# A transformer block's first phase rewritten: weights centered instead of tokens, key norms moved into the exponential, and a 512-column second product in the experts

## The chip, the cores and the metric

The kernel runs on one core of one Trainium2 chip. The time is the device time in microseconds (us) of one launch. Runs of the kernel before: 1815.79, 1815.71 and 1814.53 us, median 1815.71.

## The reference, cut to what matters

The input is one image of 256 channels and 64 x 64 = 4096 positions (tokens).

```python
x = x + conv(_ln_c(x))             # _ln_c: over the channels of a token, eps 1e-6
#   qkv = w_qkv @ x; 8 heads of 32 channels
#   q, k divided by max(norm over the head's channels, 1e-12)
#   attn = softmax(q k^T * temperature[head]); out = w_proj @ (attn v)
t = tokens(x)
t = t + ffn(_ln_t(t))              # 8 experts, the best 2 of each token:
#   w_e * (gelu(t @ W1[e] + b1[e]) @ W2[e] + b2[e]); W1 256 x 1024, W2 1024 x 256
```

All of it is float32. The kernel gets near float32 from a TensorE format that keeps fewer bits (fp32r) by splitting operands into a high and a low part and summing three products: high by high, low by high, high by low.

## The kernel before, in words

The program is three stages after one another, each a block with its own five instruction streams; a barrier stands between them. An engine works through its stream in order.

**First phase, `qkv_phase`.** Eight blocks of 512 tokens. For a block, SP loads x by channels (`x_blk`). TensorE multiplies it by a constant matrix (`means`, L227), which gives each token's mean in all partitions; VectorE subtracts it (`x_cen`, L378); ScalarE copies the result to its high part (L299), VectorE subtracts that for the low part (L384). ScalarE squares `x_cen` (L305) and TensorE sums the squares (`variances`, L234). Then TensorE projects in pairs of 128-token tiles, tokens in the partitions of the result: queries and keys together, 512 columns, six matmuls a tile (`qk`, L258), and values, 256 columns, six a tile (`v`, L267). ScalarE squares queries and keys (L320), VectorE sums by head (L417), ScalarE takes roots (L331), VectorE makes the factors (L435 to L446) and scales queries and keys (`hat`, L453). TensorE turns them so that channels stand in the partitions (`turn`, L245), ScalarE and VectorE split them (L311, L407), and SP stores the parts to DRAM (`qk_parts`, L185), and for head 0 straight into the score operands (`q_rows`, `k_rows`, L188). The phase ends when all stores have landed. GpSimd sets two constant rows at the start (L212, L214): the score operands have 128 rows, three times 32 of the three products, and in the last 32 a row of ones against a row with the shift of the exponent.

**Attention.** 8 heads by 2 halves of the queries make 16 passes; a pass has 32 steps, one for each tile of 128 keys, over 2048 queries. A step is two units of 1024 queries. For a unit TensorE makes two score matmuls of 512 columns (L571) into one of three PSUM buffers (`NS = 3`), and ScalarE writes `probs = exp(scores)` (L663). For a step TensorE makes four products with the values in 32-column strips (L583), and VectorE adds the step's probabilities to a running sum (L698), which TensorE multiplies by ones three times a pass for the denominators (L603). The order on TensorE is written out by hand, three steps a round:

```python
scores(unit); scores(unit + 1); scores(unit + 2)
products(step - 1)
scores(unit + 3); scores(unit + 4); scores(unit + 5)
products(step); products(step + 1)
```

Scores of a unit wait for the exponential of the unit three before it, whose buffer they take. After the ten rounds of a pass come two short turns of two units and one step each. The denominators follow the products of key tiles 14, 25 and 2 (of the next pass), two sets of transposes follow tiles 5 and 8 (L611, L618), and ScalarE copies sums and denominators out once a pass (L651, L655).

**Between and experts.** The projection, the second norm and the routing follow. Then 37 tiles of 256 tokens go through their expert: for a tile 48 matmuls of 256 columns for the hidden layer (L1414), Gelu with a bias read per partition (L1463), the split, and 48 matmuls of 256 columns for the second product (L1426). VectorE adds the bias (L1524), which frees the PSUM buffer, and weights the rows (L1528); GpSimd gathers and scatters rows.

Of the kernel before, what the change touches and what calls it, by code (L numbers as in the profile page):

```python
# [6 lines left out]
F32 = mybir.dt.float32  # L7
# [46 lines left out]
def qkv_phase(nc, x, w_qkv_t, temperature, qk_dram, shift_dram, v_sb, k_rows, q_rows):  # L54

    x_blocks = x.rearrange("(c p) t -> p c t", p=P)
    w_view = w_qkv_t.rearrange("(c p) o -> p c o", p=P)
    TS = TB // P
    STEP = 2
    Q = TS // STEP
    ST = STEP * P
    QK = 2 * C
    NH = 2 * HEADS  # L70
    HIGH, LOW = 0, 1
    CHUNK_TERMS = [(c, parts) for c in range(CC) for parts in ((HIGH, HIGH), (HIGH, LOW), (LOW, HIGH))]
    ROW_PARTS = [(HIGH, LOW, HIGH), (HIGH, HIGH, LOW)]
    STORES = 2 * CC + 2 * len(ROW_PARTS[0])
    with ExitStack() as ctx:
        sb, ps, sem = allocators(nc, ctx)
        w_qkv = sb("w_qkv", [P, CC, 3 * C], F32)
        w_parts = sb("w_parts", [P, 2, CC, 3 * C], F32R)
        mean_ones = sb("mean_ones", [P, P], F32)
        eps_c = sb("eps_c", [P, 1], F32)  # L80
        temp_row = sb("temp_row", [P, NH], F32)
        temp_col = sb("temp_col", [HEADS, 1], F32)
        temp_neg = sb("temp_neg", [HEADS, 1], F32)
        temp_abs = sb("temp_abs", [HEADS, 1], F32)
        shift_col = sb("shift_col", [HEADS, 1], F32)
        shift_zero = sb("shift_zero", [HEADS, TB], F32)
        shift_rows = sb("shift_rows", [HEADS, TB], F32R)
        x_blk = sb("x_blk", [P, 2, CC, TB], F32)
        x_cen = sb("x_cen", [P, CC, TB], F32)
        x_parts = sb("x_parts", [P, 2, 2, CC, TB], F32R)  # L90
        x_sq = sb("x_sq", [P, CC, TB], F32)
        std = sb("std", [P, TS], F32)
        rstd = sb("rstd", [P, TS], F32)
        rstd_temp = sb("rstd_temp", [P, TS, NH], F32)
        sq = sb("sq", [P, STEP * QK], F32)
        sum_sq = sb("sum_sq", [P, STEP * NH], F32)
        root = sb("root", [P, STEP * NH], F32)
        norm = sb("norm", [P, STEP * NH], F32)
        guarded = sb("guarded", [P, STEP * NH], F32)
        rnorm = sb("rnorm", [P, STEP * NH], F32)  # L100
        factor = sb("factor", [P, STEP * NH], F32)
        hat = sb("hat", [P, Q, STEP, QK], F32)
        parts = sb("parts", [P, 2, 2, CC, 2, TB], F32R)
        ps_stat = ps("ps_stat", [P, TB], F32)
        ps_qk = ps("ps_qk", [P, Q, STEP, QK], F32)
        ps_v = ps("ps_v", [P, STEP, C], F32)
        ps_turn = ps("ps_turn", [P, 2, CC, ST], F32)
        w_loaded = sem("w_loaded")
        x_even_loaded = sem("x_even_loaded")
        x_odd_loaded = sem("x_odd_loaded")  # L110
        temp_loaded = sem("temp_loaded")
        consts_set = sem("consts_set")
        ident_set = sem("ident0_set")
        rows_set = sem("rows_set")
        shift_step = sem("shift_step")
        shift_stored = sem("shift_stored")
        shift_loaded = sem("shift_loaded")
        mean_ready = sem("mean_ready")
        w_high_ready = sem("w_high_ready")
        w_low_ready = sem("w_low_ready")  # L120
        cen_ready = sem("cen_ready")
        x_high_ready = sem("x_high_ready")
        x_low_ready = sem("x_low_ready")
        xsq_ready = sem("xsq_ready")
        var_ready = sem("var_ready")
        std_ready = sem("std_ready")
        rstd_ready = sem("rstd_ready")
        rstd_temp_ready = sem("rstd_temp_ready")
        qk_ready = sem("qk_ready")
        sq_ready = sem("sq_ready")  # L130
        sum_ready = sem("sum_ready")
        root_ready = sem("root_ready")
        norm_ready = sem("norm_ready")
        guard_ready = sem("guard_ready")
        rnorm_ready = sem("rnorm_ready")
        factor_ready = sem("factor_ready")
        hat_ready = sem("hat_ready")
        turned = sem("turned")
        high_ready = sem("high_ready")
        low_ready = sem("low_ready")  # L140
        v_ready = sem("v_ready")
        v_copied = sem("v_copied")
        even_stored = sem("even_stored")
        odd_stored = sem("odd_stored")
        ident = sb("ident0", [P, P], F32)
        block = ctx.enter_context(nc.Block())

        x_loaded = [x_even_loaded, x_odd_loaded]
        stored = [even_stored, odd_stored]

        def over_blocks(loop, project):
            project(0, 0, first=True)
            with loop(0, NB // 2 - 1) as i:
                project(i, 1)
                project(i + 1, 0)
            project(NB // 2 - 1, 1, last=True)

        @block.sync  # L160
        def _(sp):
            for buffer_stored in stored:
                sp.sem_inc(buffer_stored, START)
            sp.dma_start(x_blk[:, 0], x_blocks[:, :, 0:TB]).then_inc(x_loaded[0], DMA)
            sp.dma_start(w_qkv[:], w_view).then_inc(w_loaded, DMA)
            sp.dma_start(x_blk[:, 1], x_blocks[:, :, TB:2 * TB]).then_inc(x_loaded[1], DMA)
            sp.dma_start(temp_col[:], temperature).then_inc(temp_loaded, DMA)
            sp.dma_start(temp_row[:, 0:HEADS], temperature.rearrange("h a -> a h").to_broadcast([P, HEADS])
                         ).then_inc(temp_loaded, DMA)
            sp.wait_ge(shift_step, 4)  # L170
            sp.wait_ge(rows_set, 2)
            for n in range(NB):
                sp.dma_start(shift_dram[:, n * TB:(n + 1) * TB].bitcast(F32), shift_rows[:].bitcast(F32)
                             ).then_inc(shift_stored, DMA)
                sp.dma_start(q_rows[3 * D:3 * D + 1, 0, n * TB:(n + 1) * TB].bitcast(F32),
                             shift_rows[0:1].bitcast(F32)).then_inc(shift_loaded, DMA)

            def store(i, u):
                tokens = bass.ds((2 * i + u) * TB, TB)
                for kind, rows in enumerate((q_rows, k_rows)):  # L180

                    sp.wait_ge(low_ready, START + 2 * Q * (2 * i + u) + 2 * (Q - 1) + kind + 1)
                    for c in range(CC):
                        dst = qk_dram[kind, :, c * P:(c + 1) * P, tokens]
                        sp.dma_start(dst.rearrange("s p t -> p s t").bitcast(F32),  # L185
                                     parts[:, u, kind, c].bitcast(F32)).then_inc(stored[u], DMA)
                    for r, part in enumerate(ROW_PARTS[kind]):
                        sp.dma_start(rows[r * D:(r + 1) * D, 0, tokens].bitcast(F32),  # L188
                                     parts[0:D, u, kind, 0, part].bitcast(F32)).then_inc(stored[u], DMA)

            with sp.Fori(0, NB // 2 - 1) as i:
                for u in range(2):
                    sp.wait_ge(cen_ready, 2 * i + u + 1)
                    sp.dma_start(x_blk[:, u], x_blocks[:, :, bass.ds((2 * i + u + 2) * TB, TB)]
                                 ).then_inc(x_loaded[u], DMA)
                    store(i, u)
            for u in range(2):
                store(NB // 2 - 1, u)
            for buffer_stored in stored:
                sp.wait_ge(buffer_stored, START + DMA * STORES * NB // 2)  # L200
            sp.wait_ge(shift_stored, DMA * NB)
            sp.wait_ge(shift_loaded, DMA * NB)

        @block.gpsimd
        def _(pool):
            nc.gpsimd.memset(ident[:], 0.0).then_inc(ident_set, 1)
            pool.wait_ge(ident_set, 1)
            nc.gpsimd.affine_select(out=ident[:], in_=ident[:], compare_op=ALU.not_equal, fill=1.0, base=0,
                                    pattern=[[-1, P]], channel_multiplier=1).then_inc(ident_set, 1)

            pool.wait_ge(ident_set, 2)
            nc.gpsimd.memset(q_rows[3 * D:, :].bitcast(F32), 0.0).then_inc(rows_set, 1)  # L212
            pool.wait_ge(rows_set, 1)
            nc.gpsimd.memset(k_rows[3 * D:, :].bitcast(F32), 1.0).then_inc(rows_set, 1)  # L214

        @block.tensor
        def _(pe):
            pe.sem_inc(var_ready, START)
            pe.sem_inc(turned, START)
            pe.wait_ge(consts_set, 1)  # L220

            def means(i, u):
                b = 2 * i + u
                pe.wait_ge(x_loaded[u], DMA * (i + 1))
                pe.wait_ge(std_ready, START + b)
                for c in range(CC):
                    mm = nc.tensor.matmul(ps_stat[:], mean_ones[:], x_blk[:, u, c], start=c == 0, stop=c == CC - 1)  # L227
                mm.then_inc(mean_ready, 1)
# [1374 lines left out]
```

## Time and profile before

| | |
|---|---|
| runs shown, median | 1815.71 us |
| profiled execution, its own time | 1817.66 us |
| its span, first to last instruction | 1815.8 us |
| PE busy, share of the span | 96% |
| VectorE (DVE) | 81% |
| ScalarE (ACT) | 74% |
| GpSimd (POOL) | 13% |
| mean granted TensorE clock | 0.977 |

The shares are means over stages with different limits: the first phase takes the first 142 us, attention 1110 us, the middle some 105 us, the experts the last 459 us. A busy PE is not a PE at its peak, since matmuls overlap and their ends are modelled; PEld is TensorE's weight loader, which works beside it.

### The profile page before, as it was taken

To read this page: it belongs to the slowest core of one execution; us is meant where nothing else is said; L and a number is where in the kernel's file an instruction comes from. 1 tells how busy PE (TensorE), PEld (TensorE's weight loads), DVE (VectorE), ACT (ScalarE), POOL (GpSimd) and SP (SyncE) were. 2 spreads that over 40 slices of the span, in tenths; PEclk is the share of its full clock that TensorE was granted. 3 is DMA by queue.
4 is the path that set the end of the run, shared out by engine and by line. 5 is a ranking of instruction groups with operands and counts; after the bars stand their busy time and mean duration, and the time that the engine had idled before them with its cause. 6 is when DMAs were issued, how large, how long until landed. Compare 5 with 4: busy or idle time off the path is not lost. (4 is left out here: it accounts for less than half of the span.)

```text
span 1815.8 us, 30457 instructions
## 1 busy us (share of the span) xinstructions
PE 1744.0 (96%) x11420; PEld 1076.0 (59%) x11421; DVE 1464.8 (81%) x1315; ACT 1346.9 (74%) x1812; POOL 238.2 (13%) x242
## 2 busy tenths in 40 slices
PE   7978999999999999999999999999859999999997
PEld 5863444444444444444444444445759999999997
DVE  5877999999999999999999999999765555455543
ACT  4547889888888888888888898895246665655543
POOL 3000000000000000000000000000004454445544
PEclk9998999999999999999999999999859999999998
DMA  2663002002002002002002002003414433344223
GB/s 98 215 212 96 4 1 64 7 1 63 8 1 62 10 1 60 11 1 59 12 1 58 13 1 83 1 1 117 162 46 98 91 68 82 70 93 93 44 44 42
DMA packets 59742, 99.56 MB, mean 55 GB/s; under 512 B 11061, under 2 KB 41525, under 8 KB 58165
## 3 DMA queue, kind: packets, MB, share of 16 engines
q1 hardware_dynamic: 45244, 78.21, 14.8%
q0 software_dynamic: 14400, 20.01, 6.7%
q8 instruction: 65, 1.06, 0.3%
q14 instruction: 33, 0.27, 0.1%
HBM read 59.75 MB, written 35.29 MB: 52 GB/s over the span
## 5 line engine op out<-in xcount | busy, mean ns | idle before, releaser
L663 ACT ACTIVATE probs<-psum 128x1024 f32<-128x1024 f32 x1024 | 967.7, 1036 | 129.7 <-PE psum L571 123.9
L698 DVE TENSOR_TENSOR group_sum<-group_sum,probs 128x2048 f32<-128x2048 f32 x416 | 953.4, 2292 | 41.9 <-ACT probs L663 1.4
L571 PE MATMUL psum<-q_rows,k_rows 128*128 128x512 f32 x2048 | 594.8, 418 | 11.0 <-POOL ident L923 11.0
L571 PEld LDWEIGHTS psum<-q_rows,k_rows 128*128 128x128 f32 x2048 | 350.8, 188 | 372.4 <-ACT probs L663 302.6
L583 PE MATMUL psum<-probs,v_tokens 128*32 128x512 f32 x4096 | 513.0, 601 | 0.0
L1463 ACT ACTIVATE h_raw<-ps_h,b_cur 128x256 f32<-128x256 f32 x296 | 122.3, 464 | 159.5 <-PE ps_h L1414 157.3
L583 PEld LDWEIGHTS psum<-probs,v_tokens 128*32 128x32 f32 x4096 | 98.7, 108 | 223.0 <-issue 169.4
L1513 DVE TENSOR_TENSOR h_parts<-h_raw,h_parts 128x512 fp32r<-128x512 f32 x148 | 102.3, 692 | 133.6 <-ACT h_parts L1468 133.5
L926 POOL MEMSET dump_zero<- 128x512 f32 x1 | 0.5, 530 | 970.4 <-PE psum L571 970.4
L1368 POOL DMA_INDIRECT out<-y,s_cols x74 | 119.7, 1618 | 61.7 <-DVE y L1528 35.6
L1414 PE MATMUL ps_h<-xt_parts,w_first 128*128 128x256 f32 x960 | 120.7, 285 | 1.9 <-DVE xt_parts L1500 1.5
L1414 PEld LDWEIGHTS ps_h<-xt_parts,w_first 128*128 128x128 f32 x960 | 118.4, 191 | 2.7 <-issue 2.7
L1426 PE MATMUL ps_y<-w_first,h_parts 128*128 128x256 f32 x960 | 118.2, 282 | 0.0
L1426 PEld LDWEIGHTS ps_y<-w_first,h_parts 128*128 128x128 f32 x960 | 114.5, 188 | 0.0
L698 DVE TENSOR_TENSOR group_sum<-probs 128x2048 f32<-128x2048 f32 x48 | 109.6, 2283 | 5.6 <-ACT probs L663 5.6
L1414 PE MATMUL ps_h<-xt_parts,w_parts 128*128 128x256 f32 x816 | 100.7, 282 | 0.0
L1426 PE MATMUL ps_y<-w_parts,h_parts 128*128 128x256 f32 x816 | 100.7, 282 | 0.0
L1468 ACT ACTIVATE h_parts<-h_raw 128x512 fp32r<-128x512 f32 x148 | 93.6, 632 | 7.6
L1414 PEld LDWEIGHTS ps_h<-xt_parts,w_parts 128*128 128x128 f32 x816 | 99.1, 188 | 0.0
L1426 PEld LDWEIGHTS ps_y<-w_parts,h_parts 128*128 128x128 f32 x816 | 97.5, 188 | 0.0
L1524 DVE TENSOR_TENSOR y_bias<-ps_y,b_all 128x512 f32<-128x512 f32 x37 | 25.5, 690 | 82.4 <-PE ps_y L1426 82.4
L1346 POOL DMA_INDIRECT x_slots<-tok,g_cols x74 | 75.8, 1024 | 42.3 <-POOL g_cols L1354 30.7
(172 smaller groups left out, 1036.6 us busy)
## 6 DMA issues: line engine op xcount, KB each, us to landing
qk_parts<-parts SPq DMA_DIRECT2D x32, 512.0 KB, 3.4
w_raw<-W SPq DMA_DIRECT2D x16, 1024.0 KB, 5.6
k_rows<-qk_parts SPq DMA_DIRECT2D x21, 512.0 KB
q_rows<-qk_parts SPq DMA_DIRECT2D x7, 1024.0 KB
x_blk<-x SPq DMA_DIRECT2D x8, 512.0 KB, 3.7
x_blk<-x_rows SPq DMA_DIRECT2D x8, 512.0 KB, 5.5
out<-x_res SPq DMA_DIRECT2D x8, 512.0 KB, 3.2
tok<-x_tok SPq DMA_DIRECT2D x8, 512.0 KB, 3.4
```

Source lines behind the costliest of these rows:

```text
L571: mm = nc.tensor.matmul(ps_s[:, unit % NS, j * TB:(j + 1) * TB], k_rows[:, h % 2, kt * P:(kt + 1) * P], q_rows[:, h % 2, q0:q0 + TB], star ...
L583: mm = nc.tensor.matmul(ps_o[j * D:(j + 1) * D, :], v_sb[:, kt, h * D:(h + 1) * D], probs[:, m % NP, j * TB:(j + 1) * TB], start=kt == 0, ...
L663: nc.scalar.activation(probs[:, m % NP, half * HQ:(half + 1) * HQ], ps_s[:, unit % NS], ACT.Exp).then_inc(exp_done, 1)
L698: nc.vector.tensor_tensor(group_sum[:, (NG * n + g) % 2], first, probs[:, m % NP], ALU.add).then_inc(add_done, 1)
L1346: nc.gpsimd.indirect_dma_start(out=x_slots[:, c], out_offset=None, in_=tok_dram[:, :], in_offset=bass.IndirectOffsetOnAxis(ap=columns[:, c ...
L1368: nc.gpsimd.indirect_dma_start(out=acc_dram[:, :], out_offset=bass.IndirectOffsetOnAxis(ap=s_cols[:, c:c + 1], axis=0), in_=y[:, c], in_of ...
L1414: mm = nc.tensor.matmul(ps_h[:, jb, k], w1[u][:, a, c, j * P:(j + 1) * P], xt[:, b, c], start=n == 0, stop=n == CC * len(TERMS) - 1)
L1426: mm = nc.tensor.matmul(ps_y[:, s], h[:, a, j, s * P:(s + 1) * P], w2[u][:, b, j], start=j == 0 and n == 0 and s == 0, stop=j == HJ - 1 an ...
L1463: last = nc.scalar.activation(h_raw[:, jb % 2, k], ps_h[:, jb, k], ACT.Gelu, bias=b1_cur[:, u, j:j + 1])
L1468: nc.scalar.activation(h[:, HIGH, jb * PAIR:(jb + 1) * PAIR], h_raw[:, jb % 2], ACT.Copy).then_inc(h_high, 1)
L1513: nc.vector.tensor_tensor(h[:, LOW, jb * PAIR:(jb + 1) * PAIR], h_raw[:, jb % 2], h[:, HIGH, jb * PAIR:(jb + 1) * PAIR].bitcast(F32), ALU. ...
L1524: nc.vector.tensor_tensor(y_bias[:], ps_y[:], b2_all[:, bass.ds(e, 1)].to_broadcast([P, CH, C]), ALU.add).then_inc(bias_added, 1)
```

## The change

First phase. The mean over the channels is taken out of the weights once (`w_cen`), so x itself is split: ScalarE makes the high part, GpSimd now makes the low part, 128 x 1024 a block. A second load of x, by tokens (`x_pos`), feeds VectorE's batch-norm statistics, which replace the two statistics products on TensorE. Keys are projected with channels in the partitions, two outputs of 512 tokens, so they need no turn and are not normed: their squares are summed by a small product (`key_sums`), and the factor, inverse norm times inverse deviation, is kept in `factors`, tokens in partitions. Queries and values are projected together, 512 columns. Queries are normed and turned as before. At the end only the row stores are waited for; the others are waited for later, by SP and once by VectorE.

Attention. The exponential reads two values per partition, `factors` as its scale and `shift` as its bias; the score operands have 96 rows.

Experts. Of the three products of 256 columns, the two with the high part of h become one of 512 columns, whose halves VectorE adds with one instruction more.

```diff
@@ qkv_phase, gpsimd
+            for b in range(NB):
+                pool.wait_ge(x_high, b + 1)
+                nc.gpsimd.tensor_tensor(x_parts[:, b % 2, LOW], x_blk[:, b % 2],
+                                        x_parts[:, b % 2, HIGH].bitcast(F32), ALU.subtract).then_inc(x_low, 1)
@@ qkv_phase, tensor
+            def keys(b):
+                pe.wait_ge(x_low, b + 1)
...
+                for o in range(CC):
...
+                            mm = nc.tensor.matmul(ps_k[:, o], w_parts[:, wa, c, o * P:(o + 1) * P],
+                                                  x_parts[:, b % 2, xa, c], start=n == 0, stop=n == 2 * len(TERMS) - 1)
...
+            for b in range(NB):
+                keys(b)
+                queries_values(b, 0)
...
+                key_sums(b)
+                if b > 0:
+                    turn(PAIRS * b - 1)
+                queries_values(b, 1)
+                turn(PAIRS * b)
+            turn(PAIRS * NB - 1)
@@ qkv_phase, scalar
+            def keys(b):
+                act.wait_ge(k_ready, b + 1)
...
+                nc.scalar.activation(k_sq[:], ps_k[:], ACT.Square).then_inc(k_squared, 1)
...
+                nc.scalar.activation(k_parts[:, b % 2, :, HIGH], ps_k[:], ACT.Copy).then_inc(k_high, 1)
+            def pair(b, p):
...
+                nc.scalar.activation(sq[:], ps_qv[:, n % 2, :, 0:C], ACT.Square).then_inc(q_squared, 1)
+                act.wait_ge(rstd_done, b + 1)
+                for s in range(STEP):
...
+                act.wait_ge(k_summed, b + 1)
...
+                nc.scalar.activation(root[:, :, HEADS:], ps_n[:, p * STEP:(p + 1) * STEP], ACT.Sqrt)
+                act.wait_ge(q_summed, n + 1)
+                nc.scalar.activation(root[:, :, 0:HEADS], sum_sq[:], ACT.Sqrt).then_inc(root_done, 1)
...
+            split_x(0)
+            split_w(0, K_COLS)
+            split_w(1, QV_COLS)
...
+            deviation(0)
+            for b in range(NB):
+                keys(b)
+                pair(b, 0)
+                if b > 0:
+                    split_q(PAIRS * b - 1)
+                if b + 1 < NB:
+                    split_x(b + 1)
+                    deviation(b + 1)
+                pair(b, 1)
+                split_q(PAIRS * b)
+            split_q(PAIRS * NB - 1)
@@ qkv_phase, vector
+            center_w(0, ps_mean_k, K_COLS)
+            low_w(0, K_COLS)
+            center_w(1, ps_mean_qv, QV_COLS)
+            low_w(1, QV_COLS)
+            statistics(0)
+            aggregate(0)
@@ attention
-    LOADS = 6 * DMA
+    LOADS = 5 * DMA
+    SCORE_ROWS = 3 * D
...
-                                      k_rows[:, h % 2, kt * P:(kt + 1) * P], q_rows[:, h % 2, q0:q0 + TB],
+                                      k_rows[0:SCORE_ROWS, h % 2, kt * P:(kt + 1) * P],
+                                      q_rows[0:SCORE_ROWS, h % 2, q0:q0 + TB],
...
-            nc.scalar.activation(probs[:, m % NP, half * HQ:(half + 1) * HQ], ps_s[:, unit % NS],
-                                 ACT.Exp).then_inc(exp_done, 1)
+            h = m // STEPS
+            nc.scalar.activation(probs[:, m % NP, half * HQ:(half + 1) * HQ], ps_s[:, unit % NS], ACT.Exp,
+                                 bias=shift[:, h:h + 1], scale=factors[:, m % KT, HEADS + h:HEADS + h + 1]
+                                 ).then_inc(exp_done, 1)
@@ expert_phase, tensor and vector
-                        for n, (a, b) in enumerate(TERMS):
-
-                            mm = nc.tensor.matmul(ps_y[:, s], h[:, a, j, s * P:(s + 1) * P], w2[u][:, b, j],
...
+                        nc.tensor.matmul(ps_y[:, s, HIGH], h[:, LOW, j, rows], w2[u][:, HIGH, j],
+                                         start=j == 0, stop=False, skip_group_check=True)
+                        mm = nc.tensor.matmul(ps_y[:, s], h[:, HIGH, j, rows], w2[u][:, :, j],
+                                              start=False, stop=j == HJ - 1, skip_group_check=True)
...
+                nc.vector.tensor_tensor(y_sum[:], y_bias[:], ps_y[:, :, LOW], ALU.add).then_inc(y_summed, 1)
```

## Rows read from the trace of the kernel before

**Rows 1.** Two stages: length, busy PE, PEld, DVE, ACT, POOL, then PEclk, DMA share, GB/s.
```profile
0.00:142.00 142.00, 115.54 (x672) 95.47 (x674) 97.54 (x172) 70.57 (x125) 15.03 (x10) 0.95 0.52 177
142.00:1252.00 1110.00, 1109.98 (x6634) 473.17 (x6636) 1063.22 (x492) 980.27 (x1055) 0.53 (x1) 1.00 0.10 24
```

**Rows 2.** Groups by line, 300 to 1200 us: busy, mean ns, idle before, releaser.
```profile
L663 ACT ACTIVATE probs<-psum 128x1024 f32<-128x1024 f32 x831 | 785.8, 1036 | 104.7 <-PE psum L571 99.8 <-DVE group_sum L698 3.9
...
L571 PEld LDWEIGHTS psum<-q_rows,k_rows 128*128 128x128 f32 x1664 | 284.1, 188 | 292.3 <-ACT probs L663 244.5 <-issue 5.9
```

**Rows 3.** ACT's timeline, two rounds: start, length, idle before in brackets.
```profile
604.15 5.61 ACT L663 ACTIVATE probs<-psum 128x1024 f32<-128x1024 f32 x6 [0.67 <-PE psum L571]
610.43 5.61 ACT L663 ACTIVATE probs<-psum 128x1024 f32<-128x1024 f32 x6 [0.68 <-PE psum L571]
```

**Rows 4.** PE's timeline in the first of these rounds.
```profile
603.30 1.66 PE L571 MATMUL psum<-q_rows,k_rows 128*128 128x512 f32 x6
...
605.89 1.91 PE L571 MATMUL psum<-q_rows,k_rows 128*128 128x512 f32 x6
607.73 1.92 PE L583 MATMUL psum<-probs,v_tokens 128*32 128x512 f32 x16
```

**Rows 5.** PE's timeline of one pass: where five of its rounds begin.
```profile
702.89 1.65 PE L571 MATMUL psum<-q_rows,k_rows 128*128 128x512 f32 x6
...
709.79 1.65 PE L571 MATMUL psum<-q_rows,k_rows 128*128 128x512 f32 x6
...
716.20 1.65 PE L571 MATMUL psum<-q_rows,k_rows 128*128 128x512 f32 x6
...
748.35 1.65 PE L571 MATMUL psum<-q_rows,k_rows 128*128 128x512 f32 x6
...
755.49 1.66 PE L571 MATMUL psum<-q_rows,k_rows 128*128 128x512 f32 x6
```

**Rows 6.** ACT's groups by line, without and with an operand read per partition.
```profile
L1463 ACT ACTIVATE h_raw<-ps_h,b_cur 128x256 f32<-128x256 f32 x296 | 122.3, 464 | 159.5 <-PE ps_h L1414 157.3 <-DVE h_parts L1513 1.9
...
L311 ACT ACTIVATE parts<-ps_turn 128x512 fp32r<-128x512 f32 x32 | 17.4, 597 | 3.9 <-PE ps_turn L245 3.9
...
L338 ACT ACTIVATE v_tokens<-ps_v,rstd 128x256 f32 x24 | 10.1, 480 | 2.5 <-PE ps_v L267 2.5
```

**Rows 7.** PE's timeline in the first phase.
```profile
60.20 1.84 PE L234 MATMUL ps_stat<-mean_ones,x_sq 128*128 128x1 f32 x16
...
71.74 2.96 PE L258 MATMUL ps_qk<-w_parts,x_parts 128*128 128x512 f32 x12
...
74.54 1.84 PE L234 MATMUL ps_stat<-mean_ones,x_sq 128*128 128x1 f32 x16
...
116.37 1.84 PE L234 MATMUL ps_stat<-mean_ones,x_sq 128*128 128x1 f32 x16
```

**Rows 8.** Groups by line: elementwise work on ACT, POOL and DVE.
```profile
L299 ACT ACTIVATE x_parts<-x_cen 128x1024 fp32r<-128x1024 f32 x8 | 8.5, 1058 | 18.0 <-DVE x_cen L378 18.0
...
L212 POOL MEMSET q_rows<- 32x8192 f32 x1 | 6.9, 6919 | 0.1
...
L1069 DVE BATCH_NORM_STATS2 stats<-x_res 128x6 f32<-128x256 f32 x32 | 11.2, 414 | 0.3
...
L384 DVE TENSOR_TENSOR x_parts<-x_cen,x_parts 128x1024 fp32r<-128x1024 f32 x8 | 9.8, 1224 | 7.9 <-ACT x_parts L299 7.9
```

**Rows 9.** Timeline at the start and the end of the first phase.
```profile
4.79 3.75 PE L227 MATMUL ps_stat<-x_blk,mean_ones 128*128 128x512 f32 x4 [4.79 <-DMA x_blk<-x]
...
8.24 1.28 ACT L361 ACT_TABLE_LOAD   x1 [8.09 <-DMA w_qkv<-w_qkv_t]
...
136.54 2.80 SPq L188 DMA_DIRECT2D k_rows<-parts  x3
...
142.01 4.91 PE L571 MATMUL psum<-q_rows,k_rows 128*128 128x512 f32 x12 [10.96 <-POOL ident L923]
```

**Rows 10.** The chain that ended last: a tile's second product in the experts.
```profile
1365.35 5.70 PE ps_y L1426 x48
```

More of the change, by code:

```diff
@@ L141, in qkv_phase @@
-        v_ready = sem("v_ready")
-        v_copied = sem("v_copied")
-        even_stored = sem("even_stored")
-        odd_stored = sem("odd_stored")
-        ident = sb("ident0", [P, P], F32)
-        block = ctx.enter_context(nc.Block())
[L148 to L158, printed above, removed]
+        w_mean = sem("w_mean")
@@ L160, in _ @@
+        row_stored = [[sem(f"row{kind}{u}_stored") for u in range(2)] for kind in range(2)]
+        block = ctx.enter_context(nc.Block())
+        q_stored, k_stored = stores_done
+        K_COLS, QV_COLS = slice(0, C), slice(C, 3 * C)
         @block.sync
         def _(sp):
[L162 to L165, printed above, removed]
@@ L166, in _, with load_x, load_rows, store @@
-            sp.dma_start(x_blk[:, 1], x_blocks[:, :, TB:2 * TB]).then_inc(x_loaded[1], DMA)
-            sp.dma_start(temp_col[:], temperature).then_inc(temp_loaded, DMA)
+            def load_x(b):
+                sp.dma_start(x_blk[:, b % 2], x_blocks[:, :, b * TB:(b + 1) * TB]).then_inc(x_loaded[b % 2], DMA)
+            def load_rows(b):
+                sp.dma_start(x_row[:, b % 2], row_blocks[:, b]).then_inc(row_loaded[b % 2], DMA)
+            def store(kind, parts, rows, which, low, stored, b):
+                u = b % 2
+                tokens = slice(b * TB, (b + 1) * TB)
+                sp.wait_ge(low, (b + 1) * (1 if kind else PAIRS))
+                for r, part in enumerate(which):
+                    sp.dma_start(rows[r * D:(r + 1) * D, 0, tokens].bitcast(F32),
+                                 parts[0:D, u, 0, part].bitcast(F32)).then_inc(row_stored[kind][u], DMA)
+                for c in range(CC):
+                    sp.dma_start(qk_dram[kind, :, c * P:(c + 1) * P, tokens].rearrange("s p t -> p s t").bitcast(F32),
+                                 parts[:, u, c].bitcast(F32)).then_inc(stored[u], DMA)
@@ L168, in _ @@
+            load_rows(0)
             sp.dma_start(temp_row[:, 0:HEADS], temperature.rearrange("h a -> a h").to_broadcast([P, HEADS])
                          ).then_inc(temp_loaded, DMA)
[L170 to L189, printed above, removed]
@@ L191, in _ @@
-            with sp.Fori(0, NB // 2 - 1) as i:
-                for u in range(2):
[L193 to L200, printed above, removed]
@@ L204, in _ @@
+            for kind in range(2):
+                for u in range(2):
+                    sp.wait_ge(row_stored[kind][u], DMA * 3 * NB // 2)
         @block.gpsimd
@@ L216, in _ @@
         @block.tensor
         def _(pe):
-            pe.sem_inc(var_ready, START)
-            pe.sem_inc(turned, START)
             pe.wait_ge(consts_set, 1)
[L222 to L225, printed above, removed]
+            for n, (loaded, out, cols) in enumerate(((w_k_loaded, ps_mean_k, K_COLS),
+                                                     (w_qv_loaded, ps_mean_qv, QV_COLS))):
+                pe.wait_ge(loaded, DMA * (n + 1))
@@ L387, in _ @@
[L387 to L394 removed]
+            nc.vector.memset(head_ones[:], 0.0).then_inc(heads_set, 1)
+            dve.wait_ge(heads_set, 1)
@@ new lines, in low_w, with statistics @@
+            def low_w(n, cols):
+                dve.wait_ge(w_high, n + 1)
+                nc.vector.tensor_tensor(w_parts[:, LOW, :, cols], w_cen[:, :, cols],
+                                        w_parts[:, HIGH, :, cols].bitcast(F32), ALU.subtract).then_inc(w_low, 1)
+            def statistics(b):
+                dve.wait_ge(row_loaded[b % 2], DMA * (b // 2 + 1))
+                if b > 0:
+                    dve.wait_ge(moments_done, b)
+                for s in range(TS):
+                    last = nc.vector.bn_stats(stats[:, s], x_row[:, b % 2, s])
+                last.then_inc(stats_done, 1)
@@ L474, in _ @@
-            over_blocks(dve.Fori, project)
+            nc.vector.tensor_scalar(shift[:], temp_low[:], EXP_SAFE, None, ALU.add)
+            deviations(0)
+            for b in range(NB):
+                low_k(b)
+                sums(PAIRS * b)
+                if b + 1 < NB:
+                    statistics(b + 1)
+                normed(b, 0)
+                if b > 0:
+                    low_q(PAIRS * b - 1)
+                if b + 1 < NB:
+                    aggregate(b + 1)
+                sums(PAIRS * b + 1)
+                if b + 1 < NB:
+                    deviations(b + 1)
+                normed(b, 1)
+                low_q(PAIRS * b)
@@ L540, in attention, with wait_for_stores @@
     head_loaded = [even_loaded, odd_loaded]
-    LOADS = 6 * DMA
+    LOADS = 5 * DMA
+    SCORE_ROWS = 3 * D
+    def wait_for_stores(engine):
+        for kind in stores_done:
+            for stored in kind:
+                engine.wait_ge(stored, DMA * CC * NB // 2)
     def sync(sp):
```

568 lines of the change are left out of this document (276 added, 292 removed).

## The prediction

> **What bounds the kernel now.** I read the stages first. Attention takes 1110 of 1816 us, the first phase 142 [rows 1]. So a thousandth of a microsecond on an instruction that attention runs 1024 times weighs as much as a whole microsecond saved once, and the exponential, which the change touches, is such an instruction.
>
> In attention three engines look full: VectorE is busy 1063 of 1110 us, TensorE all of it, ScalarE 980 [rows 1]. Shares don't say what a longer exponential would do; the waits do. ScalarE waits for TensorE's scores, TensorE's weight loader for ScalarE's probabilities, in turn [rows 2]. That is a loop, and the timelines show its links. In a plain round of three steps the scores begin at 603.30, ScalarE starts on them 0.85 later, runs exponentials 0.914 apart (six take 5.61, one alone 1.036), and then stands idle 0.67 [rows 2, 3]. TensorE's second group of six score matmuls lasts 1.91 instead of 1.66, because its last pair waits for the third exponential to free a buffer; only behind it come the two product steps at 607.73, and then the next round's scores, 6.28 after the first [rows 3, 4]. So the round is 0.85 + three exponentials (2.87) + 2.56 of TensorE. **Three of six exponentials lie on the path**, although ScalarE has idle time.
>
> The rounds of one pass: five plain, 6.28 each; two with denominators behind the single product step, 6.90; two with transposes there, 6.41; one with denominators behind the double step, 7.14 [rows 5]. The pass is 1110 / 16 = 69.4, so its two short turns have 2.12 each.
>
> In the first phase TensorE is busy nearly throughout: four blocks from 60.20 to 116.37, 14.04 a block [rows 7].
>
> **Attention, term by term.** The exponential now reads a scale and a bias per partition. No row has both; rows have each. Without such a read ScalarE takes 0.597 for 512 columns and 1.036 for 1024 [rows 2, 6], a line that gives 0.378 at 256. The value copy with a scale read takes 0.480, the Gelu with a bias read 0.464: 0.10 and 0.09 more [rows 6]. It is no start-up that back-to-back running hides: the copies, in pairs, are busy 10.1 / 24 = 0.42 each [rows 6], where the line less the exponential's overlap of 0.12 gives a pair mean of 0.32. I take the sum, 0.19 an exponential; the lower end is 0.10 (both read at once), the upper 0.20. The Trainium skill (ScalarE: Activation LUTs, "What ACT_TABLE_LOAD costs") says that each operand read per partition adds about 93 ns; by that, as an estimate, 0.186, the same term within 2 us. The trace agrees for one read; no row has two.
>
> The loop is longer by 3 x 0.19 = 0.57. Per pass: five plain rounds +2.85. The two rounds of 6.90 are TensorE's own length, since a wait for the third exponential no longer shows there (6.28 + 0.57 = 6.85): +0. The two with transposes rise from 6.41 to 6.85: +0.88. The one of 7.14 has its denominators outside the loop: +0.57. A short turn has two exponentials, 2 x 1.104 = 2.21 against 2.12: +0.18 for both. ScalarE's two copies of 128 x 512, some 0.48 each in a stream, lie today in its idle 0.67; six exponentials then take 6.62, with a copy 7.10, over 6.85 and 6.90: +0.45. Sum 4.93, by 16 passes **+79 us**. With 0.16 (a steeper line) it is 3.8 a pass, +61; with 0.20, 5.2, +84. VectorE, today end to end, gets slack and hides its adds; nothing new waits for it. The 96 rows instead of 128 I cost at nothing: the moving columns stay 512, and nothing else in the loop depends on them.
>
> **First phase.** TensorE's block loses the means and half of its transposes; keys, queries and values are 36 matmuls of 512 columns at 2.80 / 12 = 0.233 (71.74 to 74.54) [rows 7], 8.4; key sums like the variances, 1.8 [rows 7]; turns about 1 (estimate). Sum 11.2 instead of 14.04. But a new loop runs through ScalarE's order and GpSimd. From the end of block b's keys: first query and value pair 2.8, key sums 1.8, then ScalarE's two short roots with hand-over 0.6, a split of 512 columns 0.60 [rows 6], the split of the next x 1.06 [rows 8]: 6.9. The squares and value copies lie beside TensorE. Then GpSimd makes the low part, and only then TensorE may start the next keys, 2.8. GpSimd's price is in no row. Its memset of 8192 elements takes 6.92, 0.845 ns each [rows 8]; two reads and a write at that rate are 2.6 for 1024. VectorE's 1.22 for the same operation [rows 8] is the lower end; twice 2.6, 5.2, the upper. I take 2.6, as GpSimd's own row is nearest: a block of 12.3. By the Trainium skill (GPSIMD Engine Reference, "Performance versus the Vector engine") a two-input operation of 2048 float32 takes 4497 ns there, about 2.25 for half of it (estimate), and the block would be 11.95; no run here shows it.
>
> Start: the weights' mean is a float32 product like the first one, 3.75, once the weights have landed, near 8.2 [rows 9]: 12.0. Centering 1.22, high part 1.06, low part 1.22 [rows 8]: 15.5. VectorE's statistics come behind these, four at 0.41 [rows 8] and four short ones: 17.8; a table load of 1.28 [rows 9] and a root: 19.4, when ScalarE may begin on block 0's keys. Seven blocks of 12.3 more: 105.5. After the last keys TensorE has 7.9 of work, the last queries' chain of norms, turn and split some 6.4 (estimate), and stores follow: three row stores issue in 2.80, two large ones in 1.0, and 2.7 passes from 139.34 to the first scores at 142.01 [rows 9]. Attention would begin at 126.3 instead of 142.0: **-16 us**. With GpSimd at 1.22 the block is TensorE's 11.2 and the gain 24; at 5.2 the block is 14.9 and it is +2. SP issues one load a block more and fewer small stores; the loads are issued a block ahead, and DMA engines are busy 0.52 of the stage [rows 1], so that the 0.5 MB more hides; without that cover the next split of x would be late.
>
> **Experts.** 48 matmuls of 256 columns take 5.70 a tile, 0.119 each [rows 10]. Three become one of 256 and one of 512: 0.119 + 0.233 for 0.356, 16 times in each of 37 tiles: -2.6. If the short one ran at the long one's rate per column, -4. VectorE's second add hides behind the next tile's hidden layer, but not on the last tile: +0.6, half of 1.22 for half the columns [rows 8]. Together **-2 us** (-4 to +1).
>
> **Sum.** +79 - 16 - 2 = +61. The profiled execution took 1817.7 us (span 1815.8 and 1.9 around it), which gives 1879; it stands 2 above the median of the runs, so against that 1877.
>
> **The rivals.** *One read's price.* ScalarE may fetch scale and bias together. At 0.10 the loop grows 0.30: five rounds 1.5, transposes 0.34, the round of 7.14 0.3: 2.1 a pass, +34, and with -18 in all 1832 (1808 to 1850). For it: no row has both. Against: each kind costs by itself, as if fetched one after another.
>
> *The reads are hidden: faster.* If they fell into the 0.12 by which exponentials overlap, attention stays 1110 us and what is left is -18: 1798 (1774 to 1815). It decides from 0.06 an exponential downward, where attention's loss (5 + 1 rounds of 0.18 a pass, some 1.1) meets the 18. Against it stand the pairs of copies.
>
> *GpSimd as the bound of the first phase.* At 5.2 its subtraction holds every block's keys: +2 for -16, and with attention as forecast 1895 (1880 to 1903). For it: TensorE waits for nothing else so late in the block.
>
> **How the numbers follow.** The forecast, both reads in full, has 0.66; its own range is 1849 to 1891 (attention 61 to 84, first phase -24 to -10, experts -4 to +1). One read's price 0.15, hidden reads 0.08, GpSimd 0.07, 0.04 for what I don't see. The range 1812 to 1897 leaves out the hidden reads and the edges of the rest, about 0.15. Within 0.2% is 3.6 us, about what a measurement of this kernel can tell from no change. Faster: hidden reads 0.08, part of the one-read case 0.03 and 0.01, 0.12. The same: 0.03. Slower: 0.85.
>
> **What would show it.** In the profile after, the exponential's mean at 1.22 to 1.24 instead of 1.036, plain rounds 6.85 apart, TensorE's loader waiting longer for the probabilities, VectorE idle between adds, attention near 1190 us. First scores near 126; in the first phase a wait of TensorE for GpSimd ahead of the keys. A tile's second product at 5.6. A mean under 1.10 would make the sign wrong; one near 1.13 would mean the one-read case.

## The result, and the profile after

The changed kernel takes 1873.37 us (median of four runs, 1871.34 to 1873.88), the kernel before beside it 1815.75: 1.0315 times as long, 95% interval 1.0297 to 1.0333. The profiled execution has a span of 1872.0 us, 56.2 more than that of before. By stages, cut at the first score matmul, the first of the projection and the first expert tile:

| stage | before | after | difference |
|---|---|---|---|
| first phase | 142.01 | 122.95 | -19.06 |
| attention | 1111.54 | 1189.44 | +77.90 |
| projection, norm, routing | 100.62 | 102.14 | +1.52 |
| experts | 461.63 | 457.47 | -4.16 |

The stages after, by windows (length, then busy PE, PEld, DVE, ACT, POOL, TensorE's clock, DMA share, GB/s):

```profile
0.00:122.95 122.95, 101.50 (x489) 79.94 (x490) 79.94 (x235) 63.72 (x134) 20.14 (x16) 0.95 0.71 234
122.95:1312.39 1189.44, 1146.34 (x6641) 458.82 (x6641) 1070.85 (x494) 1153.93 (x1055) 0.53 (x1) 1.00 0.10 23
```

In attention VectorE's busy time is nearly what it was [rows 1], ScalarE's is some 174 us longer. The groups by line of the kernel after (busy, mean ns, idle before, releaser) say where it lies:

```profile
L681 ACT ACTIVATE probs<-psum,shift,factors 128x1024 f32<-128x1024 f32 x1024 | 1142.9, 1214 | 34.5 <-PE psum L587 18.4
```

```profile
L719 DVE TENSOR_TENSOR group_sum<-probs 128x2048 f32<-128x2048 f32 x48 | 110.0, 2292 | 68.1 <-ACT probs L681 68.1
...
L587 PEld LDWEIGHTS psum<-q_rows,k_rows 96*128 96x128 f32 x2048 | 337.2, 188 | 456.1 <-ACT probs L681 395.6
```

An exponential lasts 1.214 us instead of 1.036 [rows 2]: 0.178 more. VectorE and TensorE's weight loader now wait for ScalarE. TensorE's timeline of a plain round after, against [rows 4]:

```profile
671.13 1.65 PE L587 MATMUL psum<-q_rows,k_rows 96*128 96x512 f32 x6
672.72 1.07 PE L600 MATMUL psum<-probs,v_tokens 128*32 128x512 f32 x8
673.71 1.35 PE L587 MATMUL psum<-q_rows,k_rows 96*128 96x512 f32 x4
675.42 0.73 PE L587 MATMUL psum<-q_rows,k_rows 96*128 96x512 f32 x2 [0.36 <-ACT probs L681]
676.09 1.92 PE L600 MATMUL psum<-probs,v_tokens 128*32 128x512 f32 x16
677.94 1.65 PE L587 MATMUL psum<-q_rows,k_rows 96*128 96x512 f32 x6
```

The third pair of the second score group, which before was only stretched, now stands apart and waits in the open for an exponential; the next round begins 6.81 after this one instead of 6.28. The first three rounds of a pass, in which ScalarE also makes its two copies of 128 x 512, are longer, 6.98, 7.17 and 7.06 (where these three and the fourth begin):

```profile
643.11 1.86 PE L587 MATMUL psum<-q_rows,k_rows 96*128 96x512 f32 x6
...
650.09 1.94 PE L587 MATMUL psum<-q_rows,k_rows 96*128 96x512 f32 x6
...
657.26 1.65 PE L587 MATMUL psum<-q_rows,k_rows 96*128 96x512 f32 x6
...
664.32 1.66 PE L587 MATMUL psum<-q_rows,k_rows 96*128 96x512 f32 x6
```

But ScalarE's timeline shows no idle time any more, where [rows 3] had 0.67 a round:

```profile
658.34 47.68 ACT L681 ACTIVATE probs<-psum,shift,factors 128x1024 f32<-128x1024 f32 x42
707.00 14.60 ACT L681 ACTIVATE probs<-psum,shift,factors 128x1024 f32<-128x1024 f32 x13 [0.98 <-PE psum L587]
```

That leaves two readings of the same 6.81: three exponentials on the loop, 6.28 + 3 x 0.178 = 6.81, or six exponentials end to end on a full ScalarE. The experiments begin there.

### The profile page after: what moved, and what is told of

Its sections match the earlier page's. It is cut to its first block and busy times, and to the rows that moved or that the text cites. A ratio compares the mean times of both kernels' runs of the same rounds, so it can differ in the third digit from the quotient of the medians.

```text
span 1872.0 us, 28672 instructions
## 1 busy us (share of the span) xinstructions
PE 1762.0 (94%) x10644; PEld 1018.2 (54%) x10645; DVE 1476.3 (79%) x1415; ACT 1513.5 (81%) x1821; POOL 243.2 (13%) x248
## 5 line engine op out<-in xcount | busy, mean ns | idle before, releaser
L681 ACT ACTIVATE probs<-psum,shift,factors 128x1024 f32<-128x1024 f32 x1024 | 1142.9, 1214 | 34.5 <-PE psum L587 18.4
L587 PE MATMUL psum<-q_rows,k_rows 96*128 96x512 f32 x2048 | 627.7, 427 | 49.0 <-ACT probs L681 40.9
L587 PEld LDWEIGHTS psum<-q_rows,k_rows 96*128 96x128 f32 x2048 | 337.2, 188 | 456.1 <-ACT probs L681 395.6
L1391 POOL DMA_INDIRECT out<-y,s_cols x74 | 124.5, 1683 | 80.3 <-DVE y L1554 68.6
L1451 PE MATMUL ps_y<-w_first,h_parts 128*128 128x512 f32 x320 | 112.1, 392 | 0.0
L1451 PE MATMUL ps_y<-w_parts,h_parts 128*128 128x512 f32 x272 | 95.3, 392 | 0.0
L1449 PE MATMUL ps_y<-w_first,h_parts 128*128 128x256 f32 x320 | 91.2, 285 | 0.0
L1369 POOL DMA_INDIRECT x_slots<-tok,g_cols x74 | 75.8, 1024 | 42.3 <-POOL g_cols L1377 30.7
L1449 PE MATMUL ps_y<-w_parts,h_parts 128*128 128x256 f32 x272 | 77.5, 285 | 0.0
```

The lines of the kernel that those rows point to most:

```text
L587: mm = nc.tensor.matmul(ps_s[:, unit % NS, j * TB:(j + 1) * TB], k_rows[0:SCORE_ROWS, h % 2, kt * P:(kt + 1) * P], q_rows[0:SCORE_ROWS, h ...
L681: nc.scalar.activation(probs[:, m % NP, half * HQ:(half + 1) * HQ], ps_s[:, unit % NS], ACT.Exp, bias=shift[:, h:h + 1], scale=factors[:, ...
L1369: nc.gpsimd.indirect_dma_start(out=x_slots[:, c], out_offset=None, in_=tok_dram[:, :], in_offset=bass.IndirectOffsetOnAxis(ap=columns[:, c ...
L1391: nc.gpsimd.indirect_dma_start(out=acc_dram[:, :], out_offset=bass.IndirectOffsetOnAxis(ap=s_cols[:, c:c + 1], axis=0), in_=y[:, c], in_of ...
L1449: nc.tensor.matmul(ps_y[:, s, HIGH], h[:, LOW, j, rows], w2[u][:, HIGH, j], start=j == 0, stop=False, skip_group_check=True)
L1451: mm = nc.tensor.matmul(ps_y[:, s], h[:, HIGH, j, rows], w2[u][:, :, j], start=False, stop=j == HJ - 1, skip_group_check=True)
```

## The experiments

**No reads.** The changed kernel with an immediate exponential (the 0.178 in the code is a factor and has nothing to do with the 0.178 us above).

```diff
-                                 bias=shift[:, h:h + 1], scale=factors[:, m % KT, HEADS + h:HEADS + h + 1]
+                                 scale=0.178
```

> The changed kernel, its exponential with a constant scale of 0.178 and no bias: the keys' norms are left out, all else stays. Theory: all of attention's 77.9 us come from the two reads. Then the exponential's mean is back at 1.04 us, plain rounds at 6.28, attention at 1111 (+-3), the time at 1795 (+-4): faster than the kernel before. Rival: the 96 rows, the later stores or the missing row of the shift cost something in attention too; then attention stays above 1116 and the time above 1800.

Measured: 1794.65 us, 0.9883 of before (0.9866 to 0.9899); exponential 1.035, attention 1111.5. The two reads are all of attention's loss; the 96 rows, the later stores and the missing row of the shift cost nothing that shows.

**One read alone.** First the scale, then the bias.

```diff
+                                 scale=factors[:, m % KT, HEADS + h:HEADS + h + 1]
```

> The changed kernel without the bias read (the shift, which is zero at these temperatures, is left out). Theory A, the loop of the prediction: the scale read alone costs about 0.10, three exponentials of a round lie on the path, so a plain round has 6.28 + 0.30 = 6.58, attention grows by 34 against the kernel without reads, time 1829 (1820 to 1840). Theory B, ScalarE as the bound: a round is the longer of the old 6.28 and six exponentials end to end; with one read these are 5.61 + 0.6 = 6.2, under 6.28, so attention stays within 5 of the kernel without reads, time 1795 to 1801. Theory C, the first read pays for both: exponential mean 1.21, time 1873.

```diff
+                                 bias=shift[:, h:h + 1], scale=0.178
```

> The changed kernel with the bias read and a constant scale of 0.178 (the keys' norms are left out). The bias read alone at 0.09. Theory A (loop): plain rounds 6.55, some +30 in attention against the kernel without reads, time 1825 (1816 to 1836). Theory B (ScalarE end to end): +0 to +5, time 1795 to 1801. Theory C (one read pays for both): 1873. If scale and bias cost the same, this run and the one with the scale alone agree within 4 us.

Measured: 1828.30 (1.0066, 1.0049 to 1.0083) and 1827.16 (1.0062, 1.0045 to 1.0079); attention 1145.4 and 1144.2, so 33.9 and 32.6 more than without reads. That is theory A. The group and ScalarE's timeline with the scale alone:

```profile
L681 ACT ACTIVATE probs<-psum,factors 128x1024 f32<-128x1024 f32 x1024 | 1054.5, 1120 | 77.9 <-PE psum L587 77.4 <-DVE group_sum L719 0.4
```

```profile
664.49 6.14 ACT L681 ACTIVATE probs<-psum,factors 128x1024 f32<-128x1024 f32 x6 [0.40 <-PE psum L587]
671.05 6.14 ACT L681 ACTIVATE probs<-psum,factors 128x1024 f32<-128x1024 f32 x6 [0.41 <-PE psum L587]
```

ScalarE stands idle 0.41 in each round, and yet the round has grown from 6.28 to 6.56 (671.05 - 664.49). A ScalarE that is full can't be the reason; three exponentials that are 0.084 longer each, 0.25, are nearly all of it. Each read costs by itself: 0.084 for the scale, 0.083 for the bias, 0.178 for both.

**Both reads on the kernel before.** The same from the other side.

```diff
+                                 bias=zeros[:, h:h + 1], scale=units[:, m % KT, h:h + 1]).then_inc(exp_done, 1)
```

> The kernel before, with nothing changed but its exponential, which reads a scale of ones and a bias of zeros per partition, as the changed kernel does with its factors. Theory: the two reads are all of attention's loss, whatever stands around them: attention 1111.5 + 78 = 1189.5, time 1894 (1890 to 1898). Rival: part of the 78 us comes with the 96 rows or the other stores, and the time stays under 1885.

Measured: 1895.67 (1.0436, 1.0419 to 1.0454); attention 1190.5, 79.0 more. The theory holds.

**Another order on TensorE, both reads kept.** With both reads the two readings differ in what an order without the third exponential on its path can win.

```diff
-            for _ in range(KT // 3):
...
+            for _ in range(KT):
+                scores(unit)
+                scores(unit + 1)
+                if step > 0:
+                    products(step - 1)
+                unit, step = unit + 2, step + 1
```

> The changed kernel with both reads, but TensorE's order in attention is two units and one step throughout, as in the pass's two short turns, instead of rounds of three steps. Theory A: no buffer wait on a third exponential is left, a step has two exponentials of 1.104 = 2.21, a pass some 72.5 instead of 74.3, so about 29 us less, time 1844 (1835 to 1855). Theory B: ScalarE already runs end to end at 1.135 an exponential; 64 of these and two copies of 0.5 are 73.6 a pass, so at most 11 us less, time 1862 to 1874; ScalarE shows no idle time in a plain round in either order.

Measured: 1884.59 (1.0375, 1.0358 to 1.0393). Both theories miss, it is 11 us slower than the changed kernel. The groups name a wait that neither had counted (idle before the products, in the last field):

```profile
L600 PE MATMUL psum<-probs,v_tokens 128*32 128x512 f32 x4096 | 574.0, 610 | 24.1 <-ACT out_raw L656 24.0
```

The first product of a pass waits for ScalarE's copy of the last pass's sums, which stands behind the third exponential; in this order that product comes earlier. TensorE stands idle 1.60 there in 15 passes. The wait also costs more than itself. Behind seven of the fifteen the granted clock then falls from its upper level, 2.4 GHz, to the lower, 1.2 GHz (0.50 in the window 727 to 729 us, 1.00 before and behind), and four score matmuls take 2.08 instead of 1.20:

```profile
722.85 1.20 PE L587 MATMUL psum<-q_rows,k_rows 96*128 96x512 f32 x4
725.64 1.49 PE L600 MATMUL psum<-probs,v_tokens 128*32 128x512 f32 x8 [1.60 <-ACT out_raw L656]
727.07 2.08 PE L587 MATMUL psum<-q_rows,k_rows 96*128 96x512 f32 x4
```

From one such wait to the next it is 75.8 where the clock fell, 74.3 where it stayed after the same wait: 1.5 in each of seven passes, about 11 us. So the copy was moved ahead by one exponential:

```diff
-    COPY_OUT_AFTER = 2
+    COPY_OUT_AFTER = 1
```

> The changed kernel with short turns throughout, and the sums copied out one exponential earlier (behind the second of a pass instead of the third). In the run with short turns TensorE's first product of a pass waits 1.5 us for that copy, 24 us in 16 passes. Theory A (the order on TensorE, with ScalarE waiting in it, bounds attention, also with both reads): without that wait 24 us less, 1860 (1850 to 1868), below the changed kernel's 1873. Theory B (ScalarE is full at 1.135 an exponential): it can't go below 1865 and comes to 1872 to 1882. Rival: the earlier copy makes ScalarE wait for the last step's products, nothing won, 1884 +-3.

Measured: 1857.05 (1.0228, 1.0211 to 1.0245), 16.3 less than the changed kernel, which the full ScalarE excluded. That wait is down to 7.6 us, and the clock stays at 1.00 from 140 us to attention's end; the shorter wait, 16.4, and the 11 of the clock come to the 27.5 us between the two runs. ScalarE's timeline shows how fast it can go with both reads:

```profile
673.62 24.22 ACT L669 ACTIVATE probs<-psum,shift,factors 128x1024 f32<-128x1024 f32 x22 [0.56 <-DVE group_sum L707]
```

The slower run before it has stretches of the same pace (22 in 24.22, from 685.96). Take the last exponential's 1.21 off and divide: (24.22 - 1.21) / 21 = 1.096 from one start to the next. In the changed kernel it is (47.68 - 1.21) / 41 = 1.133. So there ScalarE was late by 0.04 an exponential, 0.2 a round, without one idle gap in the timeline: an exponential that begins 1.133 after another that lasts 1.21 overlaps it all the same.

**The experts' change alone**, on the kernel before.

```diff
-                            mm = nc.tensor.matmul(ps_y[:, s], h[:, a, j, s * P:(s + 1) * P], w2[u][:, b, j],
...
+                        nc.tensor.matmul(ps_y[:, s, HIGH], h[:, LOW, j, rows], w2[u][:, HIGH, j],
...
+                        mm = nc.tensor.matmul(ps_y[:, s], h[:, HIGH, j, rows], w2[u][:, :, j],
```

> The kernel before with the experts' change alone: the 512-column second product and VectorE's second add. The prediction's term: 0.119 + 0.233 for 0.356, 16 times in 37 tiles, and 0.6 at the end: second product 5.64 a tile instead of 5.70, time 2 us less, 1813.7 (1811.5 to 1815). Rival 1: the short product runs at the long one's rate per column, 4 us less, 1811.7. Rival 2: the second add and the later release of the buffer cost as much as the products give, 1815.7 +-1.

Measured: 1811.23 (0.9974, 0.9965 to 0.9984), 4.5 less: the time of rival 1. TensorE's timeline of a second product and the next hidden layer, first in the kernel before, then with the change:

```profile
1448.74 5.95 PE L1426 MATMUL ps_y<-w_parts,h_parts 128*128 128x256 f32 x48
1454.52 5.92 PE L1414 MATMUL ps_h<-xt_parts,w_parts 128*128 128x256 f32 x48
```

```profile
1506.08 0.36 PE L1428 MATMUL ps_y<-w_first,h_parts 128*128 128x256 f32 x1
1506.28 0.39 PE L1430 MATMUL ps_y<-w_first,h_parts 128*128 128x512 f32 x1
1506.51 0.28 PE L1428 MATMUL ps_y<-w_first,h_parts 128*128 128x256 f32 x1
...
1511.72 5.91 PE L1416 MATMUL ps_h<-xt_parts,w_first 128*128 128x256 f32 x48
```

Begin to begin, 5.78 became 5.64. Tiles of before mostly stood 11.82 or 11.90 apart, now 11.75: some 0.11 a tile, in 37 tiles about 4. Behind the first pair a short and a long matmul together take 0.347 ((1511.72 - 1506.51) / 15), near the 0.350 of rival 1; the forecast's was 0.352. By stages the experts take 3.9 less in this trace.

**The split of x earlier.** In the changed kernel TensorE waits for GpSimd ahead of every block's keys (its timeline, one block and the next):

```profile
65.01 3.07 PE L228 MATMUL psum<-x_parts,w_parts 128*128 128x512 f32 x12 [0.52 <-POOL x_parts L205]
...
77.14 3.07 PE L228 MATMUL psum<-x_parts,w_parts 128*128 128x512 f32 x12 [0.52 <-POOL x_parts L205]
```

```diff
                 keys(b)
+                if b + 1 < NB:
+                    split_x(b + 1)
                 pair(b, 0)
                 if b > 0:
                     split_q(PAIRS * b - 1)
                 if b + 1 < NB:
-                    split_x(b + 1)
                     deviation(b + 1)
```

> The changed kernel with one line moved: ScalarE splits the next block's x right behind the keys' squares and copies, ahead of the first query pair's work, so that GpSimd's subtraction (2.37 us) begins some 4 us earlier. Theory: GpSimd's late start holds every block's keys (TensorE idle 0.5 to 0.8 a block); the block goes from 12.13 to TensorE's own 11.3 to 11.6, seven times, time 1867 to 1870. Rival: ScalarE's 1.05 us now delays the squares and value copies of the first pair, which TensorE waits for in turn, so the block stays at 12.0 to 12.3 and the time at 1873 +-2.

Measured: 1866.62 (1.0281, 1.0267 to 1.0295), 6.7 less than the changed kernel and just under the theory's range, attention from 115.67 (7.3 earlier, of which 1.2 lie ahead of block 0's keys). The wait is gone, and the block is TensorE's own 11.36:

```profile
48.30 3.06 PE L228 MATMUL psum<-x_parts,w_parts 128*128 128x512 f32 x12
...
59.66 3.03 PE L228 MATMUL psum<-x_parts,w_parts 128*128 128x512 f32 x12
```

**What the first phase and the experts are worth without the reads.** If the reads are the loss, the rest of the change should beat the kernel before.

```diff
+            for b in range(NB):
+                qk(Q * b)
+                if b > 0:
+                    turn(Q * b - 1)
+                v(Q * b)
+                qk(Q * b + 1)
+                turn(Q * b)
+                v(Q * b + 1)
+            turn(Q * NB - 1)
```

> A version without the reads: attention of the kernel before (immediate exponential, 128 score rows with the shift) and the experts' 512-column product; the first phase with weights centered once, x split directly with its low part on GpSimd (asked for early), statistics by VectorE from the second load of x, but queries and keys together by tokens, normed and turned as before. Attention 1111. TensorE's block is 14.04 without the two statistics products (1.9 and 1.85), 10.3; VectorE's, from its rows, 2.45 norming, 2.7 low parts, 2.45 sums, 1.8 statistics, 2.2 short ones, 11.6, which should bound it: a block of 11.8, attention begins near 121 instead of 142, experts 2.6 less: 1792 (1787 to 1800), faster than the kernel before by 1.3%. Rival: VectorE's chains wait for ScalarE inside each pair and the block stays near 13.5: 1805 to 1812.

Measured: 1806.31 (0.9948, 0.9934 to 0.9961). Faster, but at the rival's end. The rival's reason is not the one: blocks of 11.4 to 12 are there. Some 14 us (an estimate) are lost in three other places. GpSimd's memset of a constant row runs beside VectorE's short clamp:

```profile
23.87 6.93 POOL L208 MEMSET k_rows<- 32x8192 f32 x1
...
26.00 4.85 DVE L421 TENSOR_SCALAR guarded<-norm 128x32 f32<-128x32 f32 x1
```

The 16 shift stores in SP's queue, from 59.84 on, hold the loads of x until 68.29; and the last block's stores begin at 125.3, attention only at 135.8.

```diff
+                for n in (b - 1,) + ((NB - 1,) if b == 1 else ()):
...
+            last_large(act, 1)
...
+            last_rows(pool, 1, last_stored)
```

> The version with keys by tokens again, with three mishaps of its first phase taken out. The 16 shift stores no longer stand in one row in SP's queue (they take 8.4 us there and hold the loads of x behind them; TensorE then waits 5.0 us) but two a block; the constant rows of the keys are set by VectorE and GpSimd at the start, so that no 6.9 us memset of GpSimd runs beside VectorE's clamp, which took 4.85 instead of 0.18 us; the last block's ten stores are spread over SP, GpSimd and ScalarE instead of 7.7 us in SP's queue. Sum of the three, 5.0 + 4.6 + 4: attention begins near 122 instead of 135.8, time 1793 (1789 to 1798). Rival: VectorE, which the block loads with 11.6, takes the gaps back and little is won: 1800 to 1806.

Measured: 1799.10 (0.9909, 0.9893 to 0.9926), between the two. The clamp is back at 0.18; attention begins at 125.55, 10.2 earlier of the 13.6 that the three were to give. The end of the phase is still long: the stores are issued by 119.2, the next stage begins at 124.75.

```profile
114.59 2.40 SPq L158 DMA_DIRECT2D q_rows<-parts  x3
...
117.03 2.19 SPq L151 DMA_DIRECT2D qk_parts<-parts  x2
124.75 1.28 ACT L691 ACT_TABLE_LOAD   x1 [10.59 <-PEq L69]
```

```diff
-            for u, buffer_stored in enumerate(stored):
...
+            for u, buffer_stored in enumerate(row_stored):
...
+        wait_for_stores(sp)
         load(1)
```

> The version with keys by tokens once more, its first phase ending as the changed kernel's does: SP waits there for the row stores alone, and the large stores are waited for before the loads of the second head and once by VectorE. In the run before, the last row stores were issued at 117.0 and the last large ones at 119.2, but the next stage began at 124.75. Theory: the large stores' landing, some 5.5 us, was all that held the stage; attention begins near 120.5 instead of 125.6, time 1794 (1792 to 1796). Rival: a row store lands as late as a large one, nothing won, 1799 +-1.

Measured: 1793.55 us (0.9878, 0.9862 to 0.9895), attention from 122.07, 3.5 earlier where 5 were forecast: the large stores' landing was most of what held the stage, not all. The rest of the 5.6 lies in later stages and was not followed, so the time met its forecast in part by luck. This version beats both kernels, by 1.2% and by 4.3%.

## Why the prediction came out, point by point

- **The price of the two reads** was taken as a sum, 0.19, where no row had both. It is 0.178, and each alone 0.084 and 0.083. The Trainium skill (ScalarE: Activation LUTs, "What ACT_TABLE_LOAD costs") gave about 0.093 for each; by that the estimate was 0.186, 0.008 above what the trace shows for both.
- **Three of six exponentials on the path**: the plain rounds of 6.85 came at 6.81 to 6.83, the second of the two rounds with denominators behind the single step stayed at 6.90, the one behind the double step rose from 7.14 to 7.67 (7.71 by the forecast). The runs with one read settle it, since ScalarE is idle there and the round still grows.
- **The small terms of the pass** were off. Beside ScalarE's copies three rounds take 6.98, 7.17 and 7.06, some 0.7 over the others of their kind, where the sum had 0.45. The short turns have 2.12 and 2.14 as before, where it had 0.18 more for both.
- **Attention**, +79 forecast, +77.9 measured: so close in part by luck. With 0.178 for 0.19 the same sum gives 4.5 a pass, +72. A pass grew from 69.4 to 74.1, which is 76 in 16 passes; the other 2 lie at attention's two ends.
- **The rival of one price for both reads** falls: with one read 1828, with both 1873. Its arithmetic (0.10 an exponential, +34) met the kernel that does have only one read, 33.9, in part by luck: at the measured 0.084 it gives +28.
- **The rival of hidden reads** falls too: no reads is 1794.65, so hidden ones would have given that.
- **First phase**, -16 forecast, -19.1 measured. ScalarE begins on block 0's keys at 19.27 (19.4 forecast); in five more runs with the same first phase that is 17.76 to 19.12, and attention begins at 121.34 to 123.12. The block is 12.13 (12.3): GpSimd's subtraction takes 2.37, where 2.6 was taken from its memset. The Trainium skill (GPSIMD Engine Reference, "Performance versus the Vector engine") gave an estimate of 2.25 and by it a block of 11.95; the trace lies between that and the forecast. Seven blocks are 1 us of the difference. The other 2 are the way from the last keys to the first scores, 18.5 instead of 20.8: the last row stores issue in 1.78 rather than the 2.80 of [rows 9], and the first scores follow 2.73 behind them, so that the issue of the two large stores, 1.0 in the sum, adds nothing. The rival with GpSimd at 5.2 falls. The earlier split shows that the loop through ScalarE and GpSimd was read rightly: without it the block is TensorE's, 11.36 (11.2 forecast), and the stage gains 26.3 in that trace (24 forecast for that case).
- **Experts**, -2 forecast, -4.2 measured: this term was mis-sized. The 5.70 of [rows 10] is a piece of the chain, in which a second product begins later than in the timeline: the tile at 1448.74 has 5.70 in the one and 5.78, begin to begin, in the other, and it is by the timeline that a product after takes the forecast 5.64. The forecast itself named 4 as the bound.
- **Between attention and experts** nothing was forecast; this run shows 1.5 more, the other kernels -0.1 to 1.0. The traces show where: the granted clock is 0.50 from 1356 to 1362 us, the lower level, while the last projection runs; at the same place before it is 1.00. TensorE's timeline, first before, then after:

```profile
1297.83 3.70 PE L949 MATMUL psum<-w_proj,out_all 128*128 128x256 f32 x16
```

```profile
1357.26 6.47 PE L970 MATMUL psum<-w_proj,out_all 128*128 128x256 f32 x16
```

Why the clock fell earlier in this run was not tested.

The sum, +61 forecast, is +56.2 by the spans and +57.6 by the medians: attention 1.1, first phase 3.1 and experts 2.2 came out lower than forecast, and the stage between them 1.5 higher.

## What to carry to other kernels

Price an operand read by how often the instruction runs and how many of its copies lie on the loop: 0.178 us on 1024 exponentials cost 78 us, and three of six were enough. An engine that shows no idle time need not be full: compare the distance from start to start with the shortest that the same instruction reaches anywhere. A wait of TensorE can cost more than its length, if the clock falls behind it: seven such falls cost 11 us here. When work moves to GpSimd, look at when its input becomes ready in the other engine's queue before looking at its own speed: moving one split by a few instructions was worth 6.7 us here.

## What the hardware did that was not expected

VectorE's clamp, 128 x 32, takes 0.18 us, but 4.85 beside GpSimd's memset above, which ended at 30.80; the clamp ended at 30.85. The changed kernel has it once as well, beside the subtraction:

```profile
24.47 2.30 DVE L429 TENSOR_SCALAR guarded<-norm 128x32 f32<-128x32 f32 x1
```

```profile
24.38 2.36 POOL L205 TENSOR_TENSOR x_parts<-x_blk,x_parts 128x1024 fp32r<-128x1024 f32 x1 [15.70 <-ACT x_parts L294]
```

Again both end together, at 26.77 and 26.74. With the memset moved, the clamp was at 0.18 in that place. Not every VectorE instruction waits so: beside the same memset a reciprocal (at 25.44) and a product of two operands (at 25.78) took 0.17 and 0.18. The Trainium skill (SBUF — State Buffer, "Who interferes with whom") says that such a one-input VectorE operation can, on conditions on its operands, use both of VectorE's port pairs, that one of them is shared with GpSimd, and that the later of the two engines waits for the whole of the other's instruction; the trace agrees in the times, since the clamp began second in both places and ended with GpSimd, while no run shows the ports.

The last two large stores of the first phase were issued by 119.2, but the stage that waited for them began 5.5 us later; with the wait on the small row stores alone it began 3.7 us after SP had issued the last of them (117.60 and 121.28).
